# A graph network's pair list: SyncE reads the entries of four pairs with one register load per turn

### Which function is being tuned?

```python
# layer 0 (attention); h = relu(layernorm(x))
m = leaky_relu(xl[src] + xr[dst] + edge_attr @ We, 0.2)
logits = m @ att
ex = exp(logits - segment_max(logits, dst)[dst])
out = segment_sum(xl[src] * (ex / segment_sum(ex, dst)[dst]), dst)
# layer 1 (messages)
em = relu(layer_norm(concat([x[src], x[dst]]) @ msg_w + msg_b)) * edge_weight
messages = segment_sum(em, dst) / counts
```

### What does the change do?

SyncE no longer reads list entries where it needs them, three loads for each pair (b of an earlier pair, c of pair k + 3, c and b of pair k + 2). One load ahead of a turn of four slots reads c and b of all pairs that the turn touches: 8 pairs (16 entries) in the message stage, 9 pairs (18 entries) in the attention stage. The slots then take them from registers. For this the list's rows shrink from four words (c, b, b as float, b) to two (c, b), and VectorE adds the integer b to its partition number to get the node numbers. In the message stage `rel` is computed from those numbers and no longer from the list's float; the addition moves ahead of it, out of `one_hot`. GpSimd, TensorE and ScalarE are as before, but for ScalarE's two early record loads, which read the same entry.

```diff
-        pair_list = dram("pair_list", (LIST, 4), I32)
+        pair_list = dram("pair_list", (LIST, 2), I32)
...
+            listed = pair_list.rearrange("(a k) f -> a (k f)", a=1)
+
+            def pairs_of(k, count):
+
+                settle(sp)
+                _, found = nc.values_load_multi_w_load_instructions(
+                    listed[:, bass.ds(k * 2, count * 2)], engines=[sp.engine], min_val=0, max_val=N,
+                    skip_runtime_bounds_check_because="the list is built within these bounds")
+                chunks = [nc.s_assert_within(c, 0, NCH, skip_runtime_bounds_check_because="the list counts the chunks")
+                          for c in found[0::2]]
+                return list(zip(chunks, found[1::2]))
...
-                def slot(k, u, end):
+                def slot(k, u, end, near):
...
-                        b = value(sp, pair_list[bass.ds(k - back, 1), 1:2], N)
+                        b = near(-back)[1]
...
-                        load_rec(sp, s, k + 3, (u + 3) % U)
+                        load_rec(sp, s, near(3)[0], (u + 3) % U)
...
-                        c = load_pair(n, s, k + 2, v)
+                        c, to = near(2)
+                        load_dst(s, k + 2, v, c)
+                        load_window(n, s, v, to)
...
-                all_pairs(sp, slot, last, back)
+                found = pairs_of(0, U + 3)
+                for k in range(U):
+                    slot(k, k, None, lambda d: found[k + d])
+                with sp.Fori(U, last, U) as k:
+                    found = pairs_of(k - back, U + 3 + back)
+                    for u in range(U):
+                        slot(k + u, u, None, lambda d: found[u + d + back])
+                found = pairs_of(last - back, U + back)
+                for u in range(U + back):
+                    slot(last + u, u % U, u - U, lambda d: found[u + d + back])
...
-                dve.tensor_copy(lout[:, 1:2], lcol[:, 3:4])
-                dve.tensor_copy(lout[:, 3:4], lcol[:, 3:4])
-                dve.tensor_copy(lout[:, 2:3].bitcast(F32), lcol[:, 3:4]).then_inc(s_blk, 1)
+                dve.tensor_copy(lout[:, 1:2], lcol[:, 3:4]).then_inc(s_blk, 1)
...
-            def one_hot(s, k, u):
+            def nodes_of(s, k, u):
 
                 v = u % 2
                 dve.wait_ge(s.dst[v], turns(s, k, v, 2, 32, last))
-                dve.tensor_tensor(node_id[:, v:v + 1], iota_p[:, :], pair_info[:, v, 2:3].bitcast(F32), ALU.add).then_inc(s.id, 1)
+                dve.tensor_tensor(node_id[:, v:v + 1], iota_p[:, :], pair_info[:, v, 1:2], ALU.add).then_inc(s.id, 1)
+
+            def one_hot(s, k, u):
+
+                v = u % 2
+                if s is gat:
+                    nodes_of(s, k, u)
...
                 dve.wait_ge(s.rec[u], turns(s, k, u, U, 16, last))
-                dve.wait_ge(s.dst[v], turns(s, k, v, 2, 32, last))
-                dve.tensor_scalar(rel[:, v, :], rec[:, u, T:2 * T], pair_info[:, v, 2:3].bitcast(F32), None,
-                                  ALU.subtract).then_inc(s.rel, 1)
+                nodes_of(s, k, u)
+                dve.wait_ge(s.id, k + 1)
+                dve.tensor_scalar(rel[:, v, :], rec[:, u, T:2 * T], node_id[:, v:v + 1], iota_p[:, :],
+                                  ALU.subtract, ALU.add).then_inc(s.rel, 1)
```

More of the change, by code:

```diff
@@ L141, in gnn_layers @@
         bn_s = sb("bn_s", [P, 4])
-        pair_info = sb("pair_info", [P, 2, 4], I32)
+        pair_info = sb("pair_info", [P, 2, 2], I32)
         rec = sb("rec", [P, U, 3 * T])
@@ L214, in gnn_layers @@
         lcol = take(4)
-        lout = take(4).bitcast(I32)
+        lout = take(2).bitcast(I32)
         at[0] = dense
@@ L397, in value, with chunk_of, load_rec @@
                                   skip_runtime_bounds_check_because="the list is built within these bounds")
-        def load_rec(eng, s, k, u):
-            c = value(eng, pair_list[bass.ds(k, 1), 0:1], NCH)
+        def chunk_of(eng, k):
+            return value(eng, pair_list[bass.ds(k, 1), 0:1], NCH)
+        def load_rec(eng, s, c, u):
             eng.dma_start(rec[:, u, :].rearrange("p (f t) -> p f t", f=3),
@@ L492, in load_dst @@
             def load_dst(s, k, v, c):
-                sp.dma_start(pair_info[:, v, :], pair_list[bass.ds(k, 1), :].to_broadcast([P, 4])).then_inc(s.dst[v], 16)
+                sp.dma_start(pair_info[:, v, :], pair_list[bass.ds(k, 1), :].to_broadcast([P, 2])).then_inc(s.dst[v], 16)
                 sp.dma_start(dstb[:, v, :], dst_perm[bass.ds(c, 1), :].to_broadcast([P, CH])).then_inc(s.dst[v], 16)
@@ L622, in _ @@
             for k in range(3):
-                load_rec(sp, msg, k, k)
+                load_rec(sp, msg, chunk_of(sp, k), k)
             firsts = first_destinations(1, msg)
@@ L1128, in _ @@
             for k in range(1, 3):
-                load_rec(act, gat, k, k)
+                load_rec(act, gat, chunk_of(act, k), k)
             raw_deviations(0)
@@ L1544, in _ @@
             sum_bank = [banks[6], banks[7]]
+            def nodes_of(s, k, u):
+                v = u % 2
+                dve.wait_ge(s.dst[v], turns(s, k, v, 2, 32, last))
+                dve.tensor_tensor(node_id[:, v:v + 1], iota_p[:, :], pair_info[:, v, 1:2], ALU.add).then_inc(s.id, 1)
             def one_hot(s, k, u):
                 v = u % 2
-                dve.wait_ge(s.dst[v], turns(s, k, v, 2, 32, last))
-                dve.tensor_tensor(node_id[:, v:v + 1], iota_p[:, :], pair_info[:, v, 2:3].bitcast(F32), ALU.add).then_inc(s.id, 1)
+                if s is gat:
+                    nodes_of(s, k, u)
                 dve.wait_ge(s.id, k + 1)
```

### What did one profiled run look like?

How to read it: one execution, slowest core, us unless ns; L and a number is a source line. 1 busy time by engine, 2 the same in 40 slices (tenths; PEclk the granted TensorE clock), 3 DMA queues, 4 the chain that set the end, 5 groups by cost and what they waited for, 6 DMA issues and landing times.

```text
span 3048.9 us, 45075 instructions
## 1 busy us (share of the span) xinstructions
PE 1883.7 (62%) x10064; PEld 1375.3 (45%) x10064; DVE 1533.0 (50%) x5042; ACT 1037.9 (34%) x3847; POOL 1624.0 (53%) x1709
## 2 busy tenths in 40 slices
PE   5466676666667666667655555565565555555665
PEld 4244444544445444444534444444443444444444
DVE  7444444444544544445665454544544545545456
ACT  5133333333333333334523333333323323333335
POOL 5565565666556656650264555555555555555530
PEclk8688888888888889888777777677777777777778
DMA  8322222222222322224422222222222222222213
GB/s 213 114 70 75 73 70 75 75 70 75 74 71 73 77 74 75 71 73 107 145 55 58 63 71 66 60 72 65 65 68 63 69 66 61 72 65 68 67 52 88
DMA packets 222657, 233.58 MB, mean 77 GB/s; under 512 B 116266, under 2 KB 166332, under 8 KB 222533
## 3 DMA queue, kind: packets, MB, share of 16 engines
q0 software_dynamic: 55168, 114.83, 15.1%
q1 hardware_dynamic: 165958, 117.37, 14.0%
q10 hardware_dynamic: 1472, 0.73, 0.1%
HBM read 196.29 MB, written 36.46 MB: 76 GB/s over the span
## 4 chain that ended last, share of the span: by engine, by line
PE 39%; issue 25%; another core or an unknown queue 18%; DVE 8%; ACT 6%; DMA 2%; SPq 1%; ACTq 0%; DVEq 0%
PE psum L961 8%; PE psum L943 8%; PE psum L948 6%; PE psum L870 5%; PE psum L835 4%; PE psum L852 3%; PE psum L842 3%; ACT room L1184 2%; ACT room L1175 2%; PE psum L860 2%; DVE room L1759 1%; DVE room L1783 1%; PE psum L770 1%; DVE room L1769 1%
## 5 line engine op out<-in xcount | busy, mean ns | idle before, releaser
L695 POOL DMA_INDIRECT room<-src_table,rec x1638 | 1571.1, 959 | 1196.5 <-issue 455.2
L1234 ACT ACTIVATE room<-psum 128x128 f32<-128x128 f32 x832 | 219.9, 276 | 953.4 <-DVE room L1769 785.7
L1769 DVE TENSOR_TENSOR room<-psum,msg_g 128x384 f32<-128x384 f32 (+1 forms) x256 | 150.4, 587 | 703.7 <-remote 539.0
L870 PE MATMUL psum<-room 128*125 128x128 f32 x1664 | 286.9, 319 | 346.5 <-ACT room L1184 285.6
L961 PE MATMUL psum<-room 128*125 128x128 f32 x1664 | 350.3, 355 | 218.8 <-issue 192.8
L1583 DVE TENSOR_TENSOR room<-psum,room 128x384 f32<-128x384 f32 (+1 forms) x256 | 151.3, 591 | 639.7 <-ACT room L1166 499.1
L943 PE MATMUL psum<-room,ident 128*128 128x384 f32 (+1 forms) x512 | 328.0, 732 | 213.7 <-issue 196.0
L961 PEld LDWEIGHTS psum<-room 128*125 128x125 f32 x1664 | 300.0, 257 | 280.4 <-issue 251.4
L870 PEld LDWEIGHTS psum<-room 128*125 128x125 f32 x1664 | 242.0, 220 | 388.7 <-ACT room L1184 313.7
L1166 ACT ACTIVATE room<-psum 128x384 f32<-128x384 f32 (+1 forms) x256 | 132.3, 517 | 813.5 <-remote 482.0
L948 PE MATMUL psum<-room 125*128 125x128 bf16 x2496 | 269.5, 265 | 173.3 <-issue 173.0
(11 more groups left out here) (223 smaller groups left out, 2234.7 us busy)
## 6 DMA issues: line engine op xcount, KB each, us to landing
room<-dst_perm SPq DMA_DIRECT2D x128, 416.0 KB
room<-src_table,rec POOLq DMA_INDIRECT x1638
room<-dst_table SPq DMA_DIRECT2D x128, 64.0 KB
src_table<-rows SPq DMA_DIRECT2D x24, 224.0 KB
dst_table<-rows SPq DMA_DIRECT2D x24, 224.0 KB
st_in<-state SPq DMA_DIRECT2D x64, 65.5 KB
st_in<-state SPq DMA_DIRECT2D x64, 64.0 KB
state<-st_out SPq DMA_DIRECT2D x64, 64.0 KB
```

The costliest lines, as they stand in the source:

```text
L695: pool.indirect_dma_start(out=xg[:, u, t * P:(t + 1) * P], out_offset=None, in_=table[:, :], in_offset=bass.IndirectOffsetOnAxis(ap=rec[:, ...
L870: i = nc.tensor.matmul(sum_bank[u % 2][0:W, 0:D], prob[:, c, t - t0, 0:W], xg[:, u, t * P:(t + 1) * P], start=(t == 0), stop=(t == T - 1), ...
L1234: i = nc.scalar.activation(sq[:, j * P:(j + 1) * P], msg_bank[b][:, j * P:(j + 1) * P], ACT.Square, accum_out=var_e[:, c, j:j + 1])
```

### How fast was the old version?

| | before |
|---|---|
| median of 3 runs | 3053.54 us (3048.74 to 3054.22) |
| profiled execution's own time | 3050.74 us |
| its span in the profile | 3048.9 us |
| PE, DVE, ACT, POOL busy | 62%, 50%, 34%, 53% |
| granted TensorE clock, mean | 0.784 |
| attention stage, a stretch of 1240 us (400 to 1640) | PE 829.43 us, POOL 678.44 us busy |
| message stage, a stretch of 1160 us (1820 to 2980) | PE 679.05 us, POOL 620.87 us busy |

### What happened to the run time?

Run time went up by 8.3%.

| | before | after |
|---|---|---|
| median of ten runs | 3051.14 us (3032.28 to 3060.51) | 3304.14 us (3290.64 to 3310.73) |
| ratio after / before | | 1.0834, 95% interval 1.0806 to 1.0862 |
| profiled execution: span, mean TensorE clock | 3048.9 us, 0.784 | 3312.8 us, 0.754 |

The account below looks back on a forecast made before the run. The prediction put little of SyncE's saving (about 730 us over 128 pairs) on the path to the end, since SyncE itself waits for TensorE and VectorE. Gain about 0.1 us a pair, 13 us: likeliest 3040 us, 3008 to 3063.

Parts of the forecast that it names:

- some 7.5 us of loads a pair: SyncE, pair stages: three loads removed, 2.4 + 2.4 + 2.7 us a pair; net of the new load some 23 us a turn.
- the strongest way to a slower kernel: Head of a turn, ahead of st_in: 7 us load against 2.4; half of 4.6 us in 32 turns, 74 us; 3077 us.
- its work only moves: VectorE: the node-number addition goes ahead of rel, with one more short wait; no gain or loss in us given.
- earlier loads then wait longer: SyncE: already waits for TensorE (208.1 us) and VectorE's st_out (107.2 us), so its earlier loads would only wait longer.
- GpSimd waits 134.4 us of 700 for rec, which should shrink: Message stage: GpSimd's 134.4 us wait for rec should shrink, but it gathers three pairs ahead of TensorE.
- TensorE's 95.6 us of gaps inside its own matmuls: Message stage, L948: 95.6 us of gaps inside runs of TensorE's own matmuls, which no load of SyncE releases.

### Why was the prediction wrong?

The forecast was 3040 us, with 3008 to 3063 as its range; measured were 3304.14 us, a ratio of 1.0834 (1.0806 to 1.0862).

**The main cause.** SyncE, rid of its register loads, triggers the edge records of pair k + 3 while GpSimd is still gathering for pair k + 2. GpSimd starts the next 13 gathers right behind, and bursts of 13 join to bursts of 26: 27 of them in the message stage, none before. While gathers are issued one behind the other, TensorE gets through about 50 matmuls, and then only one in some 2 us until the burst ends. That was some 5 us for each burst of 13 and is some 20 us for one of 26; TensorE's gaps between matmuls of one line rise from 271 to 566 us in 59 pairs, and a pair takes 26.67 us in place of 22.17. Shown by three runs: with the records' trigger held back until the gathers ahead of it have landed, and nothing else undone, the kernel takes 3018.78 us, 1.4% less than before the change; with the register load ahead of that trigger put back alone it takes 3100.22 us; with a load of about the same length put back behind the trigger, 3289.76 us (one run). That the starving comes from the gathers shows in a run with 4 of the 13: the gaps fall to 5 us. Which part of a gather does it, the issuing, its descriptors or its packets, stays open.

**What SyncE saves.** Said was: some 7.5 us of loads a pair. The pauses between its triggers fell from 2.42 to 0.52 and from 2.71 to 0.51 us. This step was nearly right; the two pauses held some 4.1 us of load where it put 5.1, so the three loads are some 6.0 us a pair (1.9, 1.9 and 2.2, an estimate that takes the load ahead of st_in for as long as the one ahead of rec). With 7.5 us for the load ahead of the turn SyncE saves some 16 us a turn, where the prediction had 23.

**What the load at the turn's head costs.** Said was 7 us against 2.4 there before, and this carried the strongest way to a slower kernel, with 3077 us. The size was about right: in the message stage the load of 16 entries takes 6.51 us, with 1.03 us ahead of it for the list's address, and a load of one entry 0.63 us behind the same address (medians). But it isn't what made the kernel slower: with this load kept and only the records' trigger held back the kernel takes 3018.78 us, less than before the change. So this way to "slower" was the wrong one. What the load costs while bursts are joined, no run tells apart: none has joined bursts without it. The Trainium skill, "Runtime: NRT & Kernel Launch", "Instruction fetch mechanics", gives about 200 ns for each register of such a load. By it 15 further entries are 3 us (an estimate from that page); the trace of the message stage shows 5.88 us (6.51 less 0.63), 0.39 us for each, and the measurement decides.

**VectorE.** Said was that its work only moves. That holds: with its new order and the new list kept and the three loads back in the message stage the kernel takes 3060.77 us, as before the change (ratio 1.0003, 0.9969 to 1.0037).

**The step that failed** was that SyncE's earlier triggers would only wait longer or help: "earlier loads then wait longer", and with it "GpSimd waits 134.4 us of 700 for rec, which should shrink". It took an earlier trigger to be harmless wherever nobody had waited for it. It was the late one that kept the bursts apart, and with it TensorE fed. GpSimd's wait for the records grew instead, to 159.1 us in the same 700, in six long pieces of up to 27.0 us: after a joined burst SyncE is held up behind the state of a starved pair (its waits for it rose from 107.2 to 715.0 us) and triggers the next records late, and then two close together again.

**The row that was read past.** The prediction named TensorE's 95.6 us of gaps inside its own matmuls, and concluded that since SyncE releases nothing there, they would stay. It didn't ask what they coincide with. In the trace of before they begin 8.7 to 13.7 us after a burst of gathers begins and end soon after its last gather:

```profile
2014.81 0.50 PE L948 MATMUL psum<-room 125*128 125x128 bf16 x6
2016.47 0.22 PE L948 MATMUL psum<-room 125*128 125x128 bf16 x1 [1.15 <-issue]
2019.96 0.27 PE L948 MATMUL psum<-room 125*128 125x128 bf16 x1 [3.28 <-issue]
2020.70 0.27 PE L948 MATMUL psum<-room 125*128 125x128 bf16 x1 [0.47 <-issue]
```

GpSimd's first gather of that burst starts at 2002.25, its last at 2017.31. With 4 gathers of 13 (the other 9 tiles keep old rows, so the output isn't the layer's) the gaps are 5 us in 59 pairs: they belong to the gathers.

### What carries over to other kernels?

Before a trigger is made earlier, look at what it starts and what that runs into: here a faster feeder let two bursts of gathers join, and an engine that shares no semaphore with them paid for it. Gaps within a run of one engine's own instructions are a symptom to be explained, not a constant; lay the timelines of the other engines beside them. If transfers are best kept apart, say so with a wait on what must have ended (3018.78 us here), and don't leave it to the slowness of an instruction that a later change may take away.

### What did the runs show of the hardware?

- Behind a pause in the gathers, TensorE works through some 50 matmuls at speed (46 to 53 before the change, 50 to 59 after it) and then starves, one matmul in some 2 us, as long as gathers 1.25 us apart are issued. SyncE slows too: triggers 0.5 us apart outside a burst stand 2 to 4 us apart in it. With bursts of 4 gathers no such gaps are left (5 us in the stage).
- In the attention stage GpSimd gathers at the same pace, but mostly in rows of 6 or 7 gathers, with waits for the blocks between; there, in 400 to 1360 us, no gap of over 0.3 us lies between matmuls of one line, before the change or after it.
- The Trainium skill, "Runtime: NRT & Kernel Launch", "Instruction fetch mechanics", says that each engine's sequencer fetches its instructions over a DMA queue of its own, in blocks of 256, and that this is mostly hidden. Here what looks like a lack of instructions isn't hidden, and comes one by one, not in blocks. The profile lists 59 packets of kind "instruction" before the change and 58 after it, all on two queues, and in 1800 to 2360 us, with the starving under way, none in either kernel. So no fetch is seen where TensorE starves. Whether it is a fetch that the profile doesn't list, the descriptors of the gathers or something else that the engines share, no run here tells.
- A register load from the list takes 0.63 us for one entry, 1.01 us for two and 6.51 us for 16 (medians in the message stage), each behind a load of the list's address of some 1.0 us. In the attention stage the load of 18 entries has a median of 2.69 us; why it is shorter there, no run tells.
